# First layer's output projection on split halves of y: three fp32r products in place of one fp32 product

**Trace summary.** The page is one execution under the profiler, slowest core; times in us unless marked ns, Lnnn a source line. Parts: engine busy times, 40 slices in busy tenths (PEclk is TensorE's granted clock), DMA queues, the critical chain, the costliest instruction groups (busy, mean ns, idle before and its releaser), DMA issues. The chain is left out here.

```text
span 4536.2 us, 55301 instructions
## 1 busy us (share of the span) xinstructions
PE 4007.8 (88%) x19160; PEld 2827.2 (62%) x19160; DVE 2786.4 (61%) x5240; ACT 1687.8 (37%) x2714; POOL 820.9 (18%) x985
## 2 busy tenths in 40 slices
PE   2699999999999999999958999999812999999998
PEld 1466666666666666666635666666512777777776
DVE  5576666777666777766635666666674554555553
ACT  1354444454444444444422222222101444444442
POOL 3121222121221212122110000000011122222221
PEclk9799999999999999999979999999855999999999
DMA  8222222322222222232120111111202454555543
GB/s 317 101 101 84 101 99 87 106 92 97 95 94 99 94 102 96 87 103 92 66 90 13 64 59 58 57 57 48 78 32 62 151 152 136 159 156 155 145 137 84
DMA packets 162511, 454.56 MB, mean 100 GB/s; under 512 B 21784, under 2 KB 24168, under 8 KB 161856
## 3 DMA queue, kind: packets, MB, share of 16 engines
q1 hardware_dynamic: 143824, 402.47, 25.4%
q0 software_dynamic: 18416, 48.55, 5.0%
HBM read 372.00 MB, written 79.44 MB: 100 GB/s over the span
## 5 line engine op out<-in xcount | busy, mean ns | idle before, releaser
L590 PE MATMUL ring<-xnh,wt 128*128 128x512 f32 x1152 | 486.9, 423 | 9.3 <-ACT xnh L737 6.5
L592 PE MATMUL ring<-xnh,wt 128*128 128x512 f32 x1152 | 461.4, 401 | 0.0
L591 PE MATMUL ring<-xnl,wt 128*128 128x512 f32 x1152 | 461.3, 400 | 0.0
L700 PE MATMUL ring<-wcf,yb 128*128 128x512 f32 x1024 | 457.7, 600 | 0.0
L929 DVE SCALAR_TENSOR_TENSOR cv<-raw,cw,cv 128x512 f32<-128x512 f32 x432 | 355.3, 822 | 97.2 <-ACT cv L773 81.7
L969 DVE TENSOR_TENSOR es<-es,gm 128x512 f32<-128x512 f32 x256 | 206.5, 812 | 310.4 <-ACT es L797 310.3
L1847 ACT CAST wdh<-wdr 128x1024 fp32r<-128x1024 f32 x176 | 184.2, 1048 | 470.8 <-PE psD L1832 289.2
L700 PEld LDWEIGHTS ring<-wcf,yb 128*128 128x128 f32 x1024 | 190.7, 191 | 215.8 <-issue 215.8
L1917 DVE TENSOR_TENSOR wdl<-wdr,wdh 128x1024 fp32r<-128x1024 f32 x176 | 215.2, 1224 | 178.0 <-ACT wdh L1847 178.0
L1945 DVE TENSOR_TENSOR al<-av,ah 128x512 fp32r<-128x512 f32 (+1 forms) x176 | 121.8, 692 | 326.5 <-ACT ah L1864 326.5
L590 PEld LDWEIGHTS ring<-xnh,wt 128*128 128x128 f32 x1152 | 223.3, 194 | 113.1 <-issue 50.4
(11 more groups left out here) (309 smaller groups left out, 8107.0 us busy)
## 6 DMA issues: line engine op xcount, KB each, us to landing
wt<-win_split SPq DMA_DIRECT2D x288, 512.0 KB, 3.2
wdr<-in_w_down SPq DMA_DIRECT2D x176, 512.0 KB, 3.8
wur<-in_w_up SPq DMA_DIRECT2D x32, 682.5 KB, 5.3
rows<-xrow SPq DMA_DIRECT2D x64, 272.0 KB, 2.1
gx<-in_x_ch SPq DMA_DIRECT2D x8, 2048.0 KB, 14.0
xc<-in_x_ch SPq DMA_DIRECT2D x16, 1024.0 KB, 5.0
xres<-in_x_tok SPq DMA_DIRECT2D x64, 256.0 KB, 3.7
tokens<-xres SPq DMA_DIRECT2D x64, 256.0 KB, 2.0
```

The lines of the kernel that those rows point to most:

```text
L590: nc.tensor.matmul(out[:, :], wt[:, s, 0, q], xnh[:, i, :], start=(i == 0), stop=False)
L591: nc.tensor.matmul(out[:, :], wt[:, s, 0, q], xnl[:, i, :], start=False, stop=False)
L592: mm = nc.tensor.matmul(out[:, :], wt[:, s, 1, q], xnh[:, i, :], start=False, stop=(i == KC - 1))
L700: mm = nc.tensor.matmul(out[:, :], yb[:, d, :], wcf[:, d, :], start=(d == 0), stop=(d == NZ - 1))
```

**Starting point.**

| what | value |
|---|---|
| time, median of 3 runs | 4541.09 us (4536.38 to 4543.2) |
| profiled execution, its own time | 4538.06 us |
| its span in the profile | 4536.2 us |
| granted TensorE clock, mean over the span | 0.943 of full speed |
| TensorE matmul busy | 4007.8 us (88%) |
| VectorE / ScalarE / GpSimd busy | 2786.4 / 1687.8 / 820.9 us |
| output projection (L700), 1024 records | 457.7 us busy |

**Task.**

```python
y = ys.transpose(1, 0, 2, 3) + D[None, None, :, None] * xh
y = y.reshape(Bb, Ltok, D_INNER)                    # 8 x 1024 tokens, D_INNER = 1024
y = y * jax.nn.silu(z)
y = y * lax.rsqrt(jnp.mean(y * y, -1, keepdims=True) + EPS) * rms_w
out = jnp.einsum('bld,cd->blc', y, out_proj_w)      # 1024 -> 512 channels
c = jnp.einsum('bchw,oc->bohw', img, conv2d_w) + conv2d_b[None, :, None, None]
# then batch norm, ReLU and the residual
```

**Patch.**

`yb` is split by GpSimd into `yh` (rounded to fp32r) and `yl` (the rest), and the projection becomes three fp32r products with the halves `wch` and `wcl` of the folded weight, made in set-up by ScalarE and VectorE. The squares are taken in place, by ScalarE at a later stage (`Osq` behind `a2`), and `Oss` comes on TensorE behind `Oout` and `d1`.

```diff
-        wcf = sb("wcf", [P, NZ, C])
+        wch = sb("wch", [P, NZ, C], F32R)
+        wcl = sb("wcl", [P, NZ, C], F32R)
+            wcf = gx[:, 0]...          # set-up only
 # set-up, ScalarE
+                    for dk in range(NZ):
+                        act.wait_ge(fold_out, dk + 1)
+                        nc.scalar.copy(wch[:, dk, :], wcf[:, dk, :]).then_inc(fold_hi, 1)
 # set-up, VectorE
+                    for dk in range(NZ):
+                        v.wait_ge(fold_hi, dk + 1)
+                        nc.vector.tensor_tensor(wcl[:, dk, :], wcf[:, dk, :], wch[:, dk, :].bitcast(F32), ALU.subtract)
...
-        sq = sb("sq", [P, NZ, P])
+        yh = sb("yh", [P, NZ, P], F32R)
+        yl = sb("yl", [P, NZ, P], F32R)
-        PE_ORDER = "e0 xa xb e1 gb a0 F1 a1 dx F2 yo d0 a2 Oss Oout d1 a3 F3 d2 st F4 d3 F5".split()
+        PE_ORDER = "e0 xa xb e1 gb a0 F1 a1 dx F2 yo d0 a2 Oout d1 Oss a3 F3 d2 st F4 d3 F5".split()
-        ACT_ORDER = "e0 e1 a0 F0 Osq bd F1 a1 F2 a2 F6 a3 F3 F4 F5".split()
+        ACT_ORDER = "e0 e1 a0 F0 bd F1 a1 F2 a2 Osq F6 a3 F3 F4 F5".split()
-        POOL_ORDER = "s0 Ot dec F1 Or F2".split()
+        POOL_ORDER = "s0 Ohi Olo Ot dec F1 Or F2".split()
...
+                    if s == "Ohi":                              # GpSimd
+                        dveO.wait(pool, t, f"yg_{c}")
+                        prev(peO, pool, t, "out", c)
+                        poolO.inc(nc.gpsimd.tensor_copy(yh, yb), f"hi_{c}")
+                    if s == "Olo":
+                        poolO.wait(pool, t, f"hi_{c}")
+                        poolO.inc(nc.gpsimd.tensor_tensor(yl, yb, yh.bitcast(F32), ALU.subtract), f"lo_{c}")
                     if s == "Ot":                               # t4, t2, t1: now on yb in place of sq
...
                     if s == "Oout":                             # TensorE
-                        dveO.wait(pe, t, f"yg_{c}")
+                        poolO.wait(pe, t, f"lo_{c}")
                         for d in range(NZ):
-                            mm = nc.tensor.matmul(out[:, :], yb[:, d, :], wcf[:, d, :], start=(d == 0), stop=(d == NZ - 1))
+                            nc.tensor.matmul(out[:, :], yh[:, d, :], wch[:, d, :], start=(d == 0), stop=False)
+                            nc.tensor.matmul(out[:, :], yh[:, d, :], wcl[:, d, :], start=False, stop=False)
+                            mm = nc.tensor.matmul(out[:, :], yl[:, d, :], wch[:, d, :], start=False, stop=(d == NZ - 1))
...
                     if s == "Osq":                              # ScalarE
-                        dveO.wait(act, t, f"yg_{c}")
-                        prev(peO, act, t, "ss", c)
-                        actO.inc(nc.scalar.activation(sq, y, ACT.Square), f"sq_{c}")
+                        poolO.wait(act, t, f"lo_{c}")
+                        actO.inc(nc.scalar.activation(y, y, ACT.Square), f"sq_{c}")
...
                     if s == "Oyg":                              # VectorE
-                        prev(peO, v, t, "out", c)
-                        prev(actO, v, t, "sq", c)
+                        prev(peO, v, t, "ss", c)
```

More of the change, by code:

```diff
@@ L110, in first_layer @@
             gx = sb0("gx", [P, 2, KC, L])
+            wcf = gx[:, 0].rearrange("p k n -> p (k n)").rearrange("p (d n) -> p d n", n=C)
             gst = sb0("gst", [P, KC, 2, 6])
@@ L122, in first_layer @@
             d_s, a_s, p_s, t_s = (c0.enter_context(nc.semaphore(s)) for s in ("setup_dve", "setup_act", "setup_pool", "setup_pe"))
+            fold_out, fold_hi = c0.enter_context(nc.semaphore("fold_out")), c0.enter_context(nc.semaphore("fold_hi"))
             with nc.Block() as block:
@@ L233, in _ @@
                         v.wait_ge(t_s, dk + 2)
-                        nc.vector.scalar_tensor_tensor(wcf[:, dk, :], gps[dk][:, :], rmsw[:, dk:dk + 1], bn[:, 3, :], ALU.mult, ALU.mult)
+                        nc.vector.scalar_tensor_tensor(wcf[:, dk, :], gps[dk][:, :], rmsw[:, dk:dk + 1], bn[:, 3, :], ALU.mult, ALU.mult).then_inc(fold_out, 1)
+                    for dk in range(NZ):
+                        v.wait_ge(fold_hi, dk + 1)
+                        nc.vector.tensor_tensor(wcl[:, dk, :], wcf[:, dk, :], wch[:, dk, :].bitcast(F32), ALU.subtract)
                     nc.vector.tensor_copy(gsm[:, 0, :], cmv[:, :, :, 0].rearrange("p b k -> p (b k)")).then_inc(d_s, 1)
@@ L360, in first_layer @@
         peB = Count(sem("pe_b"), per_chunk(*[s for s in PE_ORDER if s[0] not in "FO"]))
-        peO = Count(sem("pe_o"), per_chunk("ss", "out"))
+        peO = Count(sem("pe_o"), per_chunk("out", "ss"))
         conv = lambda d: [f"h{d}", f"ca{d}", f"cb{d}", f"cc{d}", f"g{d}"] + ([f"s{d-1}"] if d else [])
@@ L379, in first_layer @@
         poolB = Count(sem("pool_b"), per_chunk("dec"))
-        poolO = Count(sem("pool_o"), per_chunk("t4", "t2", "t1", "r"))
+        poolO = Count(sem("pool_o"), per_chunk("hi", "lo", "t4", "t2", "t1", "r"))
         xc_in, csd_out = sem("xc_in"), sem("csd_out")
@@ L533, in stage_o @@
                 def stage_o(t, p, s, c, mode):
+                    if s == "Ohi":
+                        dveO.wait(pool, t, f"yg_{c}")
+                        prev(peO, pool, t, "out", c)
+                        settle(pool, spare[1])
+                        poolO.inc(nc.gpsimd.tensor_copy(yh[:, :, :].rearrange("p d i -> p (d i)"), yb[:, :, :].rearrange("p d i -> p (d i)")), f"hi_{c}")
+                    if s == "Olo":
+                        poolO.wait(pool, t, f"hi_{c}")
+                        poolO.inc(nc.gpsimd.tensor_tensor(yl[:, :, :].rearrange("p d i -> p (d i)"), yb[:, :, :].rearrange("p d i -> p (d i)"), yh[:, :, :].rearrange("p d i -> p (d i)").bitcast(F32), ALU.subtract), f"lo_{c}")
                     if s == "Ot":
@@ L536, in stage_o @@
                         settle(pool, spare[1])
-                        poolO.inc(nc.gpsimd.tensor_tensor(sq[:, 0:4], sq[:, 0:4], sq[:, 4:8], ALU.add), f"t4_{c}")
+                        poolO.inc(nc.gpsimd.tensor_tensor(yb[:, 0:4], yb[:, 0:4], yb[:, 4:8], ALU.add), f"t4_{c}")
                         poolO.wait(pool, t, f"t4_{c}")
-                        poolO.inc(nc.gpsimd.tensor_tensor(sq[:, 0:2], sq[:, 0:2], sq[:, 2:4], ALU.add), f"t2_{c}")
+                        poolO.inc(nc.gpsimd.tensor_tensor(yb[:, 0:2], yb[:, 0:2], yb[:, 2:4], ALU.add), f"t2_{c}")
                         poolO.wait(pool, t, f"t2_{c}")
-                        poolO.inc(nc.gpsimd.tensor_tensor(sq[:, 0], sq[:, 0], sq[:, 1], ALU.add), f"t1_{c}")
+                        poolO.inc(nc.gpsimd.tensor_tensor(yb[:, 0], yb[:, 0], yb[:, 1], ALU.add), f"t1_{c}")
                     if s == "Or":
@@ L694, in stage_o @@
                         free(u, at, mode)
-                        mm = nc.tensor.matmul(out[:, 0:2], sq[:, 0], ones[:, 0:2], start=True, stop=True)
+                        mm = nc.tensor.matmul(out[:, 0:2], yb[:, 0], ones[:, 0:2], start=True, stop=True)
                     if s == "Oout":
-                        dveO.wait(pe, t, f"yg_{c}")
+                        poolO.wait(pe, t, f"lo_{c}")
                         free(u, at, mode)
                         for d in range(NZ):
-                            mm = nc.tensor.matmul(out[:, :], yb[:, d, :], wcf[:, d, :], start=(d == 0), stop=(d == NZ - 1))
+                            nc.tensor.matmul(out[:, :], yh[:, d, :], wch[:, d, :], start=(d == 0), stop=False)
+                            nc.tensor.matmul(out[:, :], yh[:, d, :], wcl[:, d, :], start=False, stop=False)
+                            mm = nc.tensor.matmul(out[:, :], yl[:, d, :], wch[:, d, :], start=False, stop=(d == NZ - 1))
                     peO.inc(mm, f"{s[1:]}_{c}")
@@ L812, in stage_o @@
                     if s == "Osq":
-                        dveO.wait(act, t, f"yg_{c}")
-                        prev(peO, act, t, "ss", c)
-                        actO.inc(nc.scalar.activation(sq[:, :, :].rearrange("p d i -> p (d i)"), y, ACT.Square), f"sq_{c}")
+                        poolO.wait(act, t, f"lo_{c}")
+                        actO.inc(nc.scalar.activation(y, y, ACT.Square), f"sq_{c}")
                 walk(act, ACT_ORDER, ACT_FILL, stage_a, stage_z, stage_b, stage_o)
```

**Outcome.** Run time went up by 4.2%.

The changed kernel takes 4733.05 us (4730.17 to 4733.8, 4 runs) against 4540.99 us for the kernel before (4 runs): ratio 1.0423, 95% interval 1.0405 to 1.0441. It is slower by 192 us.

The account below looks back on a forecast made before the run. The prediction took TensorE to bound the first layer: 90 us saved by the shorter projection, less 30 us of charges (waits, GpSimd's effects, set-up), about 60 us faster. It forecast 4478 us, between 4445 and 4520.

Parts of the forecast that it names:

- a wait of 0 to 0.5 us, say 15 us in all: First layer, each chunk: TensorE waits this long for the sum of the later squares, charged 15 us in all.
- What the projection takes there counts almost in full: First layer: TensorE bounds it, so a projection about 1.4 us shorter in each of 64 chunks saves 90 us.
- More GpSimd work also lengthens VectorE's masks beside it: First layer: masks lengthen beside GpSimd, and layer-norm steps queue behind the adds in one chunk of four; some 10 us more.
- The halves come early enough: Each chunk: GpSimd's copy and subtraction take about 4 to 5 us; the projection starts some 12 us after y.
- The set-up's 5 us: Set-up, before the first layer's chunks: its eight subtractions cost perhaps 5 us.
- The strongest way to the other side: Late squares hold GpSimd, delaying layer-norm and fourth mask; TensorE stands 2 us a chunk, 128 against 90: about 4580; slower 0.07.

**Why the prediction was wrong.**

The prediction was 60 us faster (4478 us, 3 us below its own sum; range 4445 to 4520); measured were 192 us slower (4733.05 us against 4540.99). **The main cause is the place of the squares.** Put behind ScalarE's third mask, they come so late in three chunks of four that TensorE stands for their sum, and its clock falls behind each longer wait. With the squares alone moved forward again the changed kernel took 4585.9 us, 147 us less; with the new order alone, in the kernel before, it took 4674.6 us, 133 us more.

- **The step that failed worst: "a wait of 0 to 0.5 us, say 15 us in all".** It was read from one chunk and taken for all 64. In that chunk ScalarE has one short piece of the input projection between the second and the third mask, done 3 us before the mask can start. In the others it has more there. In one of them it takes a tanh behind a convolution of VectorE, and the third mask's last step comes at 1031.5 us where its matmul was issued at 1024.5. TensorE's waits for the sum are 153.7 us in the trace, up to 5.8 us each. The order lists in the code show this: what fills `F2`, the slot ahead of the third mask (`a2`), differs by chunk.
- **The clock was not in the sum.** While TensorE stood for 5.6 us its granted clock went from 1.00 to 0.50 (2.4 to 1.2 GHz) and it worked some 7 us more at half rate. With the waits filled by matmuls of no use, the clock in the middle of the layer was back from 0.93 to 0.97 and the time 46 us shorter, with the squares no earlier. That is the part of these waits alone: over fourteen blocks TensorE worked at half rate 17.7 us of each block's 146.5 us, against 3.2 of 133.3 us before. By an estimate the clock cost half of the difference, 7.2 us a block or 116 us over 16 blocks. The Trainium skill, "TensorE: Matmul & The Clock Gate", section "What's actually happening", says that the slow state is the default and that activity releases it; the trace agrees, with its 0.50 after the wait and 0.99 once TensorE had been at work again.
- **"What the projection takes there counts almost in full": wrong too.** The projection's own price was right: the fp32r matmuls start 0.23 us apart. But with the products alone in place the kernel took 4512.6 us, 27 us faster and not 90. Three of four chunks kept their length to 0.3 us, and waits for VectorE's masks grew from 19 to 62 us; the granted clock fell from 0.99 to 0.97 or 0.98. A TensorE at nine tenths in every slice didn't mean that the other engines had time to spare: the chain of the other engines that ends in VectorE's masks is about as long there, and closes the gap. Durations of matmuls overlap (0.40 us long, 0.23 us apart), so the tenths also look fuller than the engine is.
- **"More GpSimd work also lengthens VectorE's masks beside it", 10 us with the layer-norm steps that queue behind GpSimd's adds: right in kind, too small by several times.** GpSimd's two passes over y, added to the kernel before with nothing reading them, cost 69 us. VectorE's product ce went from 1.50 to 2.11 us and the masks from 0.81 to 1.00 us on average. The Trainium skill, "GPSIMD Engine Reference", section "Key points", says that GpSimd shares its SBUF interfaces with VectorE and contends with instructions that have two SBUF inputs; the trace agrees, as the VectorE product with one input in PSUM stayed at 0.68 us. In the changed kernel itself ce took 2.15 us, but the masks 0.69 us, less than before; there the adds come later.
- **"The halves come early enough": right.** In a traced chunk the low half ends at 1016.9 us and the projection starts at 1024.9. The two passes take 1.04 and 2.41 us, not 4 to 5 us, and in the chunk that the prediction read y starts at 997.5, 15 us before the projection and not 12. **The set-up's 5 us: right**, the first y comes 5.5 us later.
- **The strongest way to the other side** was named as late squares that hold up layer-norm and the fourth mask, 4580 us. The late squares were the cause, but the wait at their own sum, with its clock, did the damage; TensorE's wait for the layer-norm's result was 25.5 us in the trace.

That the other engines pace the three chunks is read from these lengths and waits; no run made their work shorter. In one block of the kernel with the products alone VectorE is busy 31.9 of 36.4 us and 23.1 of 26.4 us in two of these chunks, but only 16.9 of 28.0 us in the third, where steps of the layer-norm on VectorE and ScalarE wait for one another.

**What to carry to other kernels.**

Before work is moved in an engine's fixed order, read what stands around the new place in every kind of chunk, not in the one at hand: here the same slot held a piece that was long done in one chunk and a wait of 6 us in another. A shorter stage on a busy engine is worth only what the other engines' chains leave open; shorten the stage alone, without what feeds it, to get that figure first. Passes given to GpSimd because it has time can be charged to VectorE, as here to its products that read two tensors from SBUF beside them.

**What the hardware showed that was not expected.**

- GpSimd and VectorE slow each other: beside each other the subtraction to the low half took 2.36 us, VectorE's ce 2.10 us (1.21 us on average in the kernel with the new order alone, where neither passes nor adds lie beside it), and the first add of squares 2.28 us against 1.29 us.
- A wait of 5.6 us on TensorE halved its clock for about 7 us of work behind it. Filling such waits with matmuls, with what they waited for as late as ever, gave 46 us back over the 16 blocks.
